# Mixing the gathered expert rows of pass 1 on TensorE instead of VectorE

## The chip, the cores and the metric

One core of a Trainium2 chip runs the whole kernel. The metric is the device time of one execution in microseconds (us), the median of several. TensorE is called PE here, VectorE DVE, ScalarE ACT, GpSimd POOL and SyncE SP, as in the profile; SP, ACT and POOL also issue the DMAs.

## The reference, cut to what matters

The input `x` is 4 x 1024 tokens of 256 features, f32. Three layers with residuals:

```python
x = x + 0.5 * ffn(layernorm(x))      # mixture of experts
x = x + attn(layernorm(x))           # attention by a cumulative sum
x = x + 0.5 * ffn(layernorm(x))      # the same experts again
```

`ffn` takes the softmax of 64 router logits, the 8 largest for each token, divides them by their sum, and adds the outputs of these 8 experts (256 to 2 x 64, silu(g) * u, back to 256) times these weights, plus a gated shared expert. `attn` has r = sigmoid(x Wr), k, v; a cumulative sum over time of k * v / scale, times scale and r; a mean and variance over all of a batch entry's tokens and features; and a last product with Wo.

```python
top_vals, top_idx = lax.top_k(probs, 8)
top_vals = top_vals / sum(top_vals)
out[token] = sum_k top_vals[token, k] * expert[top_idx[token, k]](h[token])   # + shared
```

## The kernel before, in words

**Passes.** The two expert layers are cut into four passes, n = 0 to 3: n = 0 and 1 are the first layer for batch entries 0, 1 and 2, 3; n = 2 and 3 the second layer for the same. A pass has 2048 tokens, 16 tiles (`HT_TILES`) of 128. The residual stream `X` stays in SBUF.

**One pass.** `route` computes logits and the shared expert; `top_k`, `rank`, `slots`, `table` (DVE, with short matmuls) give every token 8 slots in a list sorted by expert (`idx`), `weights` their weights `w8` (the factor 0.5 of the layer is in them). POOL then scatters the normalised rows into `z_sorted` in DRAM with 128 indirect DMAs (`scatter`, L518: 16 tiles, 8 slots each). A block of 192 positions of 128 slots runs the experts: rows come in by ACT's queue (`load_rows`), PE transposes them, multiplies by `wgu` (L1070) and `wdn` (L1091), and the results go to `e_out` in DRAM. `wdn` is loaded by SP for each group of four positions and has three slots. POOL fetches the results with 128 indirect DMAs (`gather`, L535) into `gat`, four slots of four rows, and `combine` (L764) on DVE adds them to `X`: one step ("tile", n, j, c) for each tile j and half c, four instructions, each multiplying a gathered row by its weight and adding `X`, each waiting for the one before.

**Order.** Passes 0 and 1 share one run of blocks, and so do 2 and 3. All engines walk the same list from `schedule()`, each in order, and each does its part of a step. Between the two runs stands the middle stage: the list `early` begins with the attentions of entries 0 and 1, whose steps alternate (`half_first`, `attend_steps`), then `routes(2)` for entries 0 and 1 and the attention of entry 2, and `spread` puts the 32 tile steps of pass 1 evenly between them, from the ninth step on. Behind the list come the attention and the routing of entry 3, `weights`, and the second run. POOL walks its own list: gather 0, gather 1, scatter 2, scatter 3. Scatter 2 needs `idx` of pass 2; a gather needs that `combine` has read the slot four steps back.

**Attention steps.** "za" normalises two tiles on ACT and transposes them on PE (L1104), "kv" and "r" are matmuls of 512 columns (L1114) with DVE scaling and scanning (L807 to L824) and a tanh on ACT (L627), "gn_mean" and "gn_var" the statistics, ACT applies them (L632), and "wo" is the last product (L1133), added to `X` by DVE (L847). In "route" steps PE transposes (L1143), multiplies by the router's and the shared expert's weights (L1164, L1150), ACT reads L660 and L666, DVE L859, L868 and L872.

**Banks.** There are eight banks of PSUM. `bank_uses` gives each product a bank and a number in that bank's sequence; `take` waits until the uses before it are read, `ready` until this one is written. In the middle stage S0, S1, ZA and ZB serve the attentions (the one of entry 0 uses GU, HT, EA, EB instead), and the routes of passes 2 and 3 use EA, EB, GU, HT.

## Time and profile before

| what | us |
|---|---|
| median of 3 runs | 1786.85 |
| lowest and highest | 1774.04, 1789.85 |
| the profiled execution: its time | 1796.02 |
| its span, first to last instruction | 1794.2 |

| engine | busy us | share |
|---|---|---|
| PE | 1151.9 | 64% |
| DVE | 895.2 | 50% |
| ACT | 543.4 | 30% |
| POOL | 1046.5 | 58% |

The mean granted clock of PE is 0.809 of full. A row of a timeline has the start in us, the length in us, the engine and line, the operation, the output and inputs, how many instructions are merged, and in brackets how long the engine was idle before and what ended that. A row of waits has who waited for whom, the total in us, how many times, and the longest. The chain of waits is followed back from the last instruction; its shares say which lines set the end of a stretch. A busy share alone doesn't.

### The profile page before, as it was taken

Reading aid. Unit: us, or ns where it says so; the run is one execution under the profiler, and the core shown is the slowest. Engines: PE = TensorE matmul, PEld = TensorE weight load, DVE = VectorE, ACT = ScalarE, POOL = GpSimd, SP = SyncE. Lnnn points to the kernel's source line nnn. Section 1 sums busy time; section 2 is a strip of 40 time slices with the busy share of each in tenths; the row PEclk is TensorE's granted clock in tenths of the full one; section 3 lists DMA queues with packets and bytes.
Section 4 is the critical chain, followed back from the end, with each engine's and each line's share of the span. In section 5 each row is a group of like instructions: output and inputs, shape, how many; then the busy total and the mean of one; then the engine's idle time right before and its main releaser. Section 6 shows DMA issues by size and latency. Waiting matters only on the chain.

```text
span 1794.2 us, 27198 instructions
## 1 busy us (share of the span) xinstructions
PE 1151.9 (64%) x7648; PEld 935.9 (52%) x7656; DVE 895.2 (50%) x2467; ACT 543.4 (30%) x1081; POOL 1046.5 (58%) x1041
## 2 busy tenths in 40 slices
PE   5305439889988888574574653598899878880000
PEld 4204327677877777333433432477688767770000
DVE  5663353223345556687787676233233545552333
ACT  4203214334544444311420312244344433430000
POOL 2277777770047664565475777777600766626776
PEclk8656659999999999786686776799999998995555
DMA  9969989998999999442344434799989999983333
GB/s 391 422 256 362 381 304 323 370 336 293 321 336 340 353 342 336 160 138 88 103 127 135 146 109 144 255 389 347 366 282 314 348 353 345 334 298 124 113 111 105
DMA packets 170828, 479.89 MB, mean 267 GB/s; under 512 B 34304, under 2 KB 104384, under 8 KB 141888
## 3 DMA queue, kind: packets, MB, share of 16 engines
q1 hardware_dynamic: 105984, 218.04, 33.7%
q0 software_dynamic: 50880, 159.45, 25.7%
q10 hardware_dynamic: 13824, 100.67, 16.7%
q8 instruction: 71, 1.16, 0.3%
q14 instruction: 69, 0.57, 0.1%
HBM read 247.34 MB, written 230.69 MB: 266 GB/s over the span
## 4 chain that ended last, share of the span: by engine, by line
PE 31%; POOL 22%; DMA 17%; issue 12%; DVE 9%; SPq 8%; ACT 2%; POOLq 0%; ACTq 0%; DVEq 0%
POOL z_sorted L518 14%; PE bank L1070 12%; DMA wdn<-in_w_dn_dram 12%; POOL gat L535 8%; PE bank L1091 8%; SPq L393 6%; PE bank L1055 5%; DMA e_out<-eo 2%; DVE X L764 2%; PE bank L1114 2%; PE bank L1164 1%; PE bank L1079 1%; DVE bn L784 1%; DMA gat<-e_out,idx 1%; DMA rows<-z_sorted 1%
## 5 line engine op out<-in xcount | busy, mean ns | idle before, releaser
L535 POOL DMA_INDIRECT gat<-e_out,idx x512 | 524.9, 1025 | 510.8 <-issue 343.6
L518 POOL DMA_INDIRECT z_sorted<-gat,idx x448 | 444.7, 993 | 202.6 <-issue 136.2
L1070 PE MATMUL bank<-wgu,zT 128*128 x3072 | 420.2, 293 | 13.0 <-DVE hid L742 7.9
L1070 PEld LDWEIGHTS bank<-wgu,zT 128*128 128x128 f32 x3072 | 383.3, 203 | 82.8 <-issue 82.8
L764 DVE SCALAR_TENSOR_TENSOR X<-gat,w,X 128x256 f32<-128x256 f32 x512 | 248.2, 485 | 138.1 <-DMA gat<-e_out,idx 124.1
L1091 PE MATMUL bank<-wdn,hT 64*128 64x256 f32 x1536 | 231.7, 422 | 93.7 <-DMA wdn<-in_w_dn_dram 69.5
L753 DVE COPY eo<-bank 128x512 f32<-128x512 f32 x192 | 132.7, 691 | 269.3 <-PE bank L1091 169.2
L578 ACT ACTIVATE zT<-bank 128x512 f32<-128x512 f32 x384 | 209.0, 597 | 91.6 <-PE bank L1055 83.1
L1055 PE MATMUL bank<-ident,rows 128*128 128x128 f32 x1536 | 202.4, 275 | 42.0 <-DMA rows<-z_sorted 42.0
L1091 PEld LDWEIGHTS bank<-wdn,hT 64*128 64x128 f32 x1536 | 142.8, 195 | 136.1 <-issue 121.0
L588 ACT ACTIVATE eo<-bank 128x512 f32<-128x512 f32 x192 | 114.8, 598 | 287.6 <-PE bank L1091 181.0
L742 DVE TENSOR_TENSOR hid<-sg,bank 128x256 f32<-128x256 f32 x192 | 80.5, 419 | 239.3 <-ACT sg L570 230.4
L1055 PEld LDWEIGHTS bank<-ident,rows 128*128 128x128 f32 x1536 | 177.2, 143 | 42.5 <-issue 42.5
L570 ACT ACTIVATE sg<-bank 128x256 f32<-128x256 f32 x192 | 73.7, 384 | 256.0 <-PE bank L1070 242.6
L735 DVE COPY hT<-bank 128x256 f32<-128x256 f32 x192 | 81.3, 424 | 33.2 <-PE bank L1079 30.7
L1143 PE MATMUL bank<-ident,zr 128*128 128x128 f32 x96 | 22.6, 381 | 93.9 <-ACT zr L593 92.3
L518 POOL DMA_INDIRECT z_sorted<-eo,idx x64 | 66.7, 1042 | 27.1 <-issue 19.2
L1079 PE MATMUL bank<-ident,hid 128*128 128x128 f32 x384 | 73.3, 273 | 0.1
L1164 PE MATMUL bank<-rw,zT 128*128 128x193 f32 x256 | 69.2, 433 | 0.0
L1143 PEld LDWEIGHTS bank<-ident,zr 128*128 128x128 f32 x96 | 16.2, 196 | 99.7 <-ACT zr L593 98.2
L1114 PE MATMUL bank<-rows,wa 128*128 128x512 f32 x144 | 67.7, 619 | 0.8 <-DVE rows L807 0.8
L593 ACT ACTIVATE zr<-X,shift,rstd 128x256 f32<-128x256 f32 x56 | 29.9, 595 | 106.4 <-DVE shift L791 73.4
(160 smaller groups left out, 939.3 us busy)
## 6 DMA issues: line engine op xcount, KB each, us to landing
rows<-z_sorted ACTq DMA_DIRECT2D x96, 1024.0 KB
e_out<-eo SPq DMA_DIRECT2D x96, 1024.0 KB
wdn<-in_w_dn_dram SPq DMA_DIRECT2D x768, 64.0 KB
z_sorted<-eo POOLq DMA_DIRECT2D x12, 2048.0 KB, 37.2
z_sorted<-eo SPq DMA_DIRECT2D x12, 2048.0 KB, 29.2
wgu<-in_w_gu_dram SPq DMA_DIRECT2D x8, 1024.0 KB, 19.6
gat<-e_out,idx POOLq DMA_INDIRECT x512
z_sorted<-gat,idx POOLq DMA_INDIRECT x448
```

The lines of the kernel that those rows point to most:

```text
L393: sp.dma_start(wdn[(j % 2) * I:(j % 2 + 1) * I, g % 3, j // 2, :], w_dn[bass.ds(e[j], 1)].rearrange("o i c -> (o i) c")).then_inc(wdn_in[g ...
L518: pool.indirect_dma_start(z_sorted[n % 2], bass.IndirectOffsetOnAxis(idx[:, n % 2, j, k:k + 1], 0), scatter_from(n, j, j + 1).rearrange("p ...
L535: pool.indirect_dma_start(gat[:, slot * HALF_K + r, :], None, e_out[n % 2], bass.IndirectOffsetOnAxis(idx[:, n % 2, j, k:k + 1], 0), bound ...
L578: nc.scalar.activation(zT[:, 2 * k:2 * k + 2, :, :].rearrange("p j k t -> p (j k t)"), bank[(ZA, ZB)[k]][:], ACT.Copy).then_inc(free, 1)
L588: nc.scalar.activation(eo[:, g // 2 % 2, b:b + QB - 1:2, :], bank[EA][:].rearrange("p (j c) -> p j c", j=2), ACT.Copy).then_inc(ea_used, 1)
L753: nc.vector.tensor_copy(eo[:, g // 2 % 2, b:b + QB - 1:2, :], bank[EB][:].rearrange("p (j c) -> p j c", j=2)).then_inc(eb_used, 1)
L764: ins = nc.vector.scalar_tensor_tensor(out=X[:, t, :], in0=gat[:, i % 4 * HALF_K + r, :], scalar=w8[:, n % 2, j, k:k + 1], in1=X[:, t, :], ...
L1055: mm = nc.tensor.transpose(bank[(ZA, ZB)[k]][:, (j * KC + kc) * P:(j * KC + kc + 1) * P], rows[:, g // 2 % 2, QB * (g % 2) + 2 * k + j, kc ...
L1070: mm = nc.tensor.matmul(bank[GU][:, j * P:(j + 1) * P], zT[:, j, kc, :], wgu[:, kc * P:][:, bass.ds(e[j], P)], start=(kc == 0), stop=(kc = ...
L1079: mm = nc.tensor.transpose(bank[HT][:, a * P:(a + 1) * P], hid[:, g % 2, 2 * a:2 * a + 2, :].rearrange("p j i -> p (j i)"), ident[:])
L1091: mm = nc.tensor.matmul(bank[(EA, EB)[j % 2]][:, a * D:(a + 1) * D], hT[half, g % 2, a, :], wdn[half, g % 3, a, :], start=True, stop=True)
L1114: mm = nc.tensor.matmul(dst[:], wa[:, w, kc, m * P:(m + 1) * P], zTa(b, c)[:, kc, :], start=(kc == 0), stop=(kc == KC - 1))
```

## The change

In pass 1 the weighted sum of a tile is made on PE. For every tile step ACT multiplies the 128x128 identity `ident` by the weight of each token (a column of `w8`), four times (`scale_ident`), into `diag`, which lies in the three slots of `wdn`. PE then multiplies these four diagonal matrices with the four gathered rows and accumulates in bank ZB (`mix`); the second half of a tile goes on in the same accumulation, so eight products make one tile. DVE adds the bank to `X` once for each tile (`take_mixed`). The waits on `combined` are replaced accordingly: POOL's `gather`, ACT's reuse of `diag` and SP's loads wait for the matmul that has read the buffer, `ln_a` for the add, and `halves` corrects the counts of passes 2 and 3. Passes 0, 2 and 3 keep `combine`. As ZB now belongs to the mix, the fourth "za" and the fourth "wo" go to S0 and every "r" to ZA. The order of steps is as it was.

```diff
--- before.py
+++ after.py
@@ -165,18 +165,18 @@
     for step in schedule():
         kind = step[0]
         if kind == "za":
-            claim(step, pick(step[1], (S0, S1, ZA, ZB)[2 * step[2] + step[3]]))
+            claim(step, pick(step[1], (S0, S1, ZA, S0)[2 * step[2] + step[3]]))
         elif kind == "kv":
             claim(("k",) + step[1:], pick(step[1], S0))
             claim(("v",) + step[1:], pick(step[1], S1))
         elif kind == "r":
-            claim(step, pick(step[1], (ZA, ZB)[step[3]]))
+            claim(step, pick(step[1], ZA))
         elif kind == "gn_mean":
             claim(step, pick(step[1], S1))
         elif kind == "gn_var":
             claim(step, pick(step[1], S0))
         elif kind == "wo":
-            claim(step, pick(step[1], (S0, S1, ZA, ZB)[step[2]]))
+            claim(step, pick(step[1], (S0, S1, ZA, S0)[step[2]]))
         elif kind == "route":
             n, h, s = step[1:]
             early = n < 2
@@ -193,6 +193,8 @@
             claim(("total",) + step[1:], HT)
         elif kind == "table":
             claim(step, HT)
+        elif kind == "tile" and step[1] == 1 and step[3] == 0:
+            claim(("mix", step[2]), ZB)
         elif kind == "begin":
             before[step[1]] = list(taken)
     return uses, before
@@ -293,6 +295,7 @@
             return eo[:, 1, 2 * i:2 * i + 2, :] if b else zr[:, i, :, :]
 
         zt = zT[:, :, :, :].rearrange("p j k t -> p (j k t)").rearrange("p (a c) -> p a c", a=2)
+        diag = wdn[:, :, :, :].rearrange("p g a (h m) -> p g (a h) m", m=P)
         scales = nc.dram_tensor("scales", (2, KC, P, T), F32).ap()
 
         full = [sem(f"full{i}") for i in range(8)]
@@ -310,6 +313,7 @@
         scattered = [sem(f"scattered{j}") for j in range(HT_TILES)]
         gathered = [sem(f"gathered{p}") for p in range(4)]
         combined = sem("combined")
+        scaled_ident, mixed = sem("scaled_ident"), sem("mixed")
         gate_read = sem("gate_read")
         ex_in, ex_done = sem("ex_in"), sem("ex_done")
         mask_done, eb_done, tab_done, idx_done = sem("mask_done"), sem("eb_done"), sem("tab_done"), sem("idx_done")
@@ -353,6 +357,16 @@
                 return zr[:, p % 2, :, :]
             return gat[:, h * TILES + 2 * p:h * TILES + 2 * p + 2, :]
 
+        def read_by_mix(eng, i):
+            if i % 2:
+                k, at = uses[("mix", i // 2)]
+                eng.wait_ge(full[k], at + 1)
+            else:
+                eng.wait_ge(mixed, i // 2 + 1)
+
+        def halves(i):
+            return i if i <= 2 * HT_TILES else i - 2 * HT_TILES
+
         def take(eng, key):
             k, i = uses[key]
             if i:
@@ -401,7 +415,7 @@
                              eo[:, g % 2, :, :]).then_inc(eo_out[g % 2], GOLD)
 
             def store_out(j, n):
-                sp.wait_ge(combined, 2 * (n * HT_TILES + j + 1))
+                sp.wait_ge(combined, halves(2 * (n * HT_TILES + j + 1)))
                 t = (n % 2) * HT_TILES + j
                 sp.dma_start(out[t // TILES, (t % TILES) * P:(t % TILES + 1) * P, :], X[:, t, :]).then_inc(stored, GOLD)
 
@@ -454,8 +468,8 @@
                                 sp.wait_ge(scattered[j], TOPK * GOLD * n)
                         elif h == 0:
                             sp.wait_ge(eo_out[0], GOLD * OCTS)
-                        if h or n % 2:
-                            sp.wait_ge(combined, 2 * (n // 2) * 2 * HT_TILES)
+                        if n > 2 or (n == 2 and h):
+                            consumed(sp, ("mix", HT_TILES - 1))
                         t = ((n % 2) * HB + h) * TILES
                         sp.dma_start(scatter_from(n, h * TILES, (h + 1) * TILES),
                                      z_rows[t * P:(t + TILES) * P, :].rearrange("(t p) c -> p t c", p=P)).then_inc(z_back[h], GOLD)
@@ -481,6 +495,8 @@
                         sp.wait_ge(scaled, i)
                         load_scale(0, *r_order[i])
                 elif kind == "begin":
+                    if step[1] == 2:
+                        read_by_mix(sp, 2 * HT_TILES - 1)
                     load_down(step[1], 0)
                 elif kind == "quad":
                     n, q = step[1:]
@@ -528,8 +544,10 @@
                     if i < 4:
                         for r in range(HALF_K):
                             pool.wait_ge(scattered[slot * HALF_K + r], TOPK * GOLD * scatters)
-                    if n * 2 * HT_TILES + i >= 4:
-                        pool.wait_ge(combined, n * 2 * HT_TILES + i - 3)
+                    if n == 1 and i >= 4:
+                        read_by_mix(pool, i - 4)
+                    elif n * 2 * HT_TILES + i >= 4:
+                        pool.wait_ge(combined, halves(n * 2 * HT_TILES + i - 3))
                     for r in range(HALF_K):
                         k = c * HALF_K + r
                         pool.indirect_dma_start(gat[:, slot * HALF_K + r, :], None, e_out[n % 2],
@@ -665,6 +683,17 @@
                         consumed(act, prev)
                     nc.scalar.activation(s_sg[:], cols[:, :, E + 1:E + 1 + I], ACT.Silu).then_inc(gate_read, 1)
 
+            def scale_ident(j, c):
+                i = 2 * j + c
+                if i == 0:
+                    act.wait_ge(eb_full, PAIR_Q)
+                if i >= 3:
+                    read_by_mix(act, i - 3)
+                for r in range(HALF_K):
+                    k = c * HALF_K + r
+                    ins = nc.scalar.activation(diag[:, i % 3, r, :], ident[:], ACT.Copy, scale=w8[:, 1, j, k:k + 1])
+                ins.then_inc(scaled_ident, 1)
+
             def scale_tables(m):
                 if m == 0:
                     act.wait_ge(const_in[4], GOLD)
@@ -690,6 +719,8 @@
                     nc.scalar.activation(logit[:], logit[:], ACT.Exp).then_inc(ex_done, 1)
                 elif kind == "scale":
                     scale_tables(step[1])
+                elif kind == "tile" and step[1] == 1:
+                    scale_ident(*step[2:])
                 elif kind == "begin":
                     n = step[1]
                     if n == 2:
@@ -753,12 +784,17 @@
                 nc.vector.tensor_copy(eo[:, g // 2 % 2, b:b + QB - 1:2, :],
                                       bank[EB][:].rearrange("p (j c) -> p j c", j=2)).then_inc(eb_used, 1)
 
+            def take_mixed(j):
+                src, free = ready(dve, ("mix", j))
+                t = HT_TILES + j
+                nc.vector.tensor_tensor(X[:, t, :], X[:, t, :], src[:, 0:D], ALU.add).then_inc(free, 1)
+
             def combine(n, j, c):
                 t = (n % 2) * HT_TILES + j
                 i = n * 2 * HT_TILES + 2 * j + c
                 dve.wait_ge(gathered[i % 4], HALF_K * GOLD * (i // 4 + 1))
                 if c:
-                    dve.wait_ge(combined, i)
+                    dve.wait_ge(combined, halves(i))
                 for r in range(HALF_K):
                     k = c * HALF_K + r
                     ins = nc.vector.scalar_tensor_tensor(out=X[:, t, :], in0=gat[:, i % 4 * HALF_K + r, :],
@@ -795,7 +831,10 @@
             def attend(step):
                 kind, b = step[0], step[1]
                 if kind == "ln_a":
-                    dve.wait_ge(combined, 2 * (b + 1) * TILES)
+                    if b < HB:
+                        dve.wait_ge(combined, 2 * (b + 1) * TILES)
+                    else:
+                        consumed(dve, ("mix", (b - HB + 1) * TILES - 1))
                     layer_stats(b, attend_stats(b)[0])
                     nc.vector.memset(carry[:, b % 2, :], 0.0)
                 elif kind == "kv":
@@ -1027,6 +1066,9 @@
                     weights(*step[1:])
                 elif kind == "scale":
                     scale_tables(step[1])
+                elif kind == "tile" and step[1] == 1:
+                    if step[3]:
+                        take_mixed(step[2])
                 elif kind == "tile":
                     combine(*step[1:])
                 elif kind == "quad":
@@ -1165,6 +1207,16 @@
                                                   rw[:, kc, :], start=(kc == 0), stop=(kc == KC - 1))
                     mm.then_inc(done, 1)
 
+            def mix(j, c):
+                i = 2 * j + c
+                pe.wait_ge(scaled_ident, i + 1)
+                pe.wait_ge(gathered[i % 4], HALF_K * GOLD * ((2 * HT_TILES + i) // 4 + 1))
+                dst, done = take(pe, ("mix", j)) if c == 0 else (bank[ZB], full[ZB])
+                for r in range(HALF_K):
+                    mm = nc.tensor.matmul(dst[:, 0:D], diag[:, i % 3, r, :], gat[:, i % 4 * HALF_K + r, :],
+                                          start=(c == 0 and r == 0), stop=(c == 1 and r == HALF_K - 1))
+                mm.then_inc(done if c else mixed, 1)
+
             def rank(n, h):
                 pe.wait_ge(mask_done, n * HB + h + 1)
                 dst, done = take(pe, ("rank", n, h))
@@ -1200,6 +1252,8 @@
                     route(*step[1:])
                 elif kind == "rank":
                     rank(*step[1:])
+                elif kind == "tile" and step[1] == 1:
+                    mix(*step[2:])
                 elif kind == "table":
                     table(step[1])
                 elif kind == "begin":
```

## Rows read from the trace of the kernel before

**Rows 1.** Waits of POOL, 732 to 959 us: total us, times, longest; then its timeline:

```profile
POOL gat L535 <- DVE X L764: 47.2, 11, 10.6
...
734.11 1.00 POOL L535 DMA_INDIRECT gat<-e_out,idx  x1 [0.30 <-issue]
...
958.91 1.01 POOL L518 DMA_INDIRECT z_sorted<-eo,idx  x1 [7.93 <-DVE idx L936]
```

**Rows 2.** Chain of waits and timeline (DVE, PE), 1115 to 1145 us:

```profile
1129.37 2.42 DMA z_sorted<-gat,idx
...
1116.07 0.34 DVE L946 TENSOR_SCALAR tab<-bank 1x192 int32<-1x192 f32 x1 [0.98 <-PE bank L1188]
...
1139.75 1.94 PE L1055 MATMUL bank<-ident,rows 128*128 128x128 f32 x8 [23.71 <-DMA rows<-z_sorted]
```

**Rows 3.** Busy us of each engine (instructions), PE clock, DMA share, GB/s, by stretch:

```profile
844.40:903.00 58.60, 31.53 (x117) 24.86 (x119) 43.60 (x174) 23.91 (x55) 28.45 (x28) 0.66 0.33 99
903.00:941.00 38.00, 27.32 (x96) 14.43 (x94) 32.65 (x86) 7.12 (x17) 29.05 (x28) 0.90 0.46 132
...
733.00:959.00 226.00, 137.61 (x442) 83.44 (x444) 175.13 (x496) 53.57 (x117) 135.32 (x129) 0.76 0.40 117
```

**Rows 4.** Groups by line, DVE, 733 to 959 us: busy, mean ns, idle before:

```profile
L764 DVE SCALAR_TENSOR_TENSOR X<-gat,w,X 128x256 f32<-128x256 f32 x116 | 56.2, 485 | 3.4
```

**Rows 5.** Shares of the chain of waits by line, stretches 733, 816.5, 844.4, 903, 941:

```profile
by line: PE bank L1114 20.2%; DVE X L764 11.4%; DMA hs_b<-scales 7.1%; issue 7.0%; DVE rows L812 6.2%; DMA inv_b<-scales 5.8%; ACT eo L593 4.9%; DVE rows L822 3.4%; DVE rows L810 3.3%; PE bank L1104 3.2%; DVE bn L784 2.9%; DVE rows L807 2.5
...
by line: PE bank L1133 46.5%; DVE X L764 13.9%; ACT ks L632 8.5%; DVE X L847 7.1%; issue 4.7%; PE bank L1121 4.3%; DVE gst L833 2.0%; DVE newt L778 1.9%; DVE gst L779 1.8%; DVE newt L776 1.8%; DVE gst L841 1.5%; DVE bn L784 1.5%; DVE gst L8
...
by line: PE bank L1164 15.3%; DVE bn L784 13.6%; PE bank L1150 8.9%; PE bank L1143 6.7%; PE bank L1104 5.5%; issue 4.7%; ACT zr L593 3.6%; ACT eo L593 3.6%; DVE mv L787 3.3%; PE bank L1156 2.8%; DVE newt L778 2.7%; DVE newt L776 2.7%; DVE r
...
by line: DVE X L764 20.5%; PE bank L1114 13.6%; DVE rows L812 6.8%; issue 5.9%; DVE X L859 5.5%; DVE ks L887 4.1%; DVE rows L822 3.7%; DVE rows L810 3.7%; DVE rows L820 3.5%; PE bank L1164 3.5%; DVE rows L807 3.4%; DVE top L882 3.0%; PE ban
```

**Rows 6.** Instructions of L859: ns least/median/most, first and last start:

```profile
L859 DVE SCALAR_TENSOR_TENSOR X<-bank,th,X x64: 473/480/485, 32.0 to 1095.1; 128x256 f32<-128x256 f32 x64
```

**Rows 7.** Timeline of PE, 816 to 845 us: start, us, instructions, idle before:

```profile
827.15 3.78 PE L1133 MATMUL bank<-wa,ks 128*128 128x256 f32 x8 [6.90 <-ACT ks L632]
834.76 1.89 PE L1133 MATMUL bank<-wa,rows 128*128 128x256 f32 x8
841.67 1.89 PE L1133 MATMUL bank<-wa,rows 128*128 128x256 f32 x8
```

**Rows 8.** Instructions of L666 and L593 on ACT; its timeline at 827 us:

```profile
L666 ACT ACTIVATE s_sg<-bank x32: 266/272/278, 21.4 to 1091.1; 128x128 f32<-128x128 f32 x32
...
L593 ACT ACTIVATE zr<-X,shift,rstd x56: 586/595/611, 135.3 to 1083.0; 128x256 f32<-128x256 f32 x56
...
827.67 2.38 ACT L632 ACTIVATE rows<-rows,aff 128x1024 f32<-128x1024 f32 x2 [0.57 <-DVE aff L842]
```

**Rows 9.** Timeline of PE at 817 us:

```profile
816.81 0.59 PE L1121 MATMUL bank<-gst,mean_w 128*128 128x1 f32 x2 [18.77 <-DVE gst L827]
```

**Rows 10.** Busy us and PE clock of ten-microsecond slices; timeline of PE in them:

```profile
805.00:815.00 10.00, 0.00 (x0) 0.00 (x0) 8.19 (x14) 0.60 (x1) 5.33 (x4) 0.50 0.35 107
885.00:895.00 10.00, 3.97 (x12) 2.59 (x12) 8.48 (x37) 3.71 (x8) 2.12 (x3) 0.50 0.07 22
905.00:915.00 10.00, 9.41 (x39) 6.17 (x39) 7.77 (x21) 3.15 (x11) 7.57 (x9) 1.00 0.38 106
...
868.60 2.04 PE L1150 MATMUL bank<-sd,s_hT 64*128 64x256 f32 x4 [5.07 <-DVE X L859]
```

**Rows 11.** Timelines of PE and DVE, 903 to 936 us:

```profile
903.95 0.63 PE L1104 MATMUL bank<-ident,eo 128*128 128x128 f32 x4
904.95 1.13 PE L1150 MATMUL bank<-sd,s_hT 64*128 64x256 f32 x4
923.54 8.83 PE L1114 MATMUL bank<-rows,wa 128*128 128x512 f32 x16
...
935.14 0.68 DVE L876 TENSOR_REDUCE row_max<-lm 128x8 f32<-128x512 f32 x1
```

## The prediction, made before the result was known

> **What bounds the kernel now.** I went from wide to narrow. The table of 40 slices puts the lowest PE share between the two expert blocks, so I asked for the waits of POOL there. The second gather of pass 1 starts at 734.11 us, the first 1.3 before it, and its first scatter of pass 2 at 958.91 us; in between it sat 47.2 us waiting for L764, the VectorE combine, and the first scatter waited 7.93 us for the slot table `idx` from VectorE [rows 1]. From 958.91 us on POOL issues scatters back to back, the last of 128 lands at 1131.8 us, the rows load follows, and PE, idle for 23.7 us, starts block 2 with it [rows 2]. So whatever moves that table moves everything behind it one for one. The edit touches nothing after that but three tiles and a few banks, and the table that PE needs besides is ready at 1116.4 us against 1139.75 us [rows 2]: that stretch has slack.
>
> The question is thus the 226 us from 733 to 959. VectorE is busy for 175.1 of them, PE 137.6, ACT 53.6, POOL 135.3 [rows 3]. The 116 combine instructions there take 56.2 us, 485 ns each, four to a step of 2.04 us [rows 4]. By share VectorE bounds the window. The chain of waits says something narrower: L764 is 11.4% of the chain in 733 to 816.5 (9.5 us), 13.9% of 27.9 us (3.9), under 2.7% of 58.6 us from 844.4 to 903 (it isn't among the lines shown: taken as 0), 20.5% of 38 us (7.8); from 941 to 959 one step of it is left before the slot table, 1.9; 23.1 us in all. A line of TensorE leads in three of the four stretches shown [rows 5]. The engines work in order and hand single pairs of tiles to each other.
>
> **What the change costs by itself.** Removed: 128 combine instructions, 32 steps. Added to VectorE: 16 adds of one bank of 256 columns; a VectorE instruction of that size with a bank and `X` as inputs takes 480 ns [rows 6], 16 x 0.48 = 7.7 us. Added to PE: 32 steps of 4 matmuls 128x128 by 256 columns of f32, which the trace shows as 8 instructions. L1133 has that form: groups of 8 start 1.73 us apart at the full clock (four from 834.76 to 841.67), and take 3.78 us where the clock is at half [rows 7]. 32 steps are 55 us at 2.4 GHz and up to 121 at 1.2. Added to ACT: 128 scalings of the identity, 128x128. The trace has none; below it lies a 128-column read of a bank (272 ns), above it the 256-column scaling out of SBUF (595 ns); two 1024-column ones take 2.38 us, some 1235 ns each, which gives 0.83 ns a column, so 490 ns [rows 8]. Neighbours overlap by 0.1 us (two of 595 ns in 1.08), so a step is 4 x 0.39 + 0.1 = 1.65 us, ends 0.8 and 2.1. ACT has 172 us idle, so the sum is covered; it counts only where PE has caught up with it.
>
> The other edits. `ZB` holds the mix alone, so `r` has one bank: its next matmul waits for a tanh of 0.6 us, and two `kv` matmul groups of 1.7 us each stand before it, so 0, at most 2 us in all; the fourth `za` and `wo` share a bank with the first: 0, at most 1 us each in three attentions. POOL's slots come free by PE now: never later than PE reads them, and it needs 167 us for all 128 gathers at 1.0 + 0.30 us each [rows 1], so a gain only if all else gets there. SP's new waits (`zin`, block 2's first weights) are for a mix long past: 0. DMA traffic is the same.
>
> **What lies on the path.** I walked the order of steps (fixed by `spread`: 32 tile steps, one in every three or four) against the trace, stretch by stretch.
> A, 733 to 816.5, ten steps. PE works through to 798.0 (816.81 - 18.77), then it is idle for 18.8 us until VectorE is through [rows 9]. Ten mixes are 17.3 us: they fill the gap, PE takes VectorE's place. Nine stand before its last `r`: 798.0 + 15.6, less some 3 us of its waits for ACT that they fill, is 810.6, and a tanh (0.6) and VectorE's last instructions behind it, some 2.8, end at 814.0: -2.5. Ends -9.5 (all hidden) and +7.8 (17.3 - 9.5).
> B, 816.5 to 844.4. `wo` is one run of PE, 827.15 to 843.4, and VectorE's combines fit beside it. Three mixes stand in the middle of it: 3 x 1.73, 0.8 for a scaling that ACT can only do behind L632, which ends at 830.05 [rows 8], and 2.0 as the clock is still at half for one of them: +8.0. The chain that VectorE holds here they take over. Ends +4 (that chain gone) and +12 (all at half clock).
> C, 844.4 to 903, routing. L764 isn't on the chain, nothing to gain. Of the eight mixes three fall into PE's waits; five, those of (7,1), (8,1), (9,1), (10,0), (10,1), stand before matmuls for which VectorE or ACT waits. One, in the slice of 885 to 895 us at half clock [rows 10], costs 3.8, four 1.8: +11.0. Ends 8.7 and 18.9 (five at either spacing).
> D, 903 to 941. PE is busy 27.3 of 38 us at a clock of 0.90, VectorE 32.7 [rows 3], and it is the stretch where L764 leads the chain. VectorE loses 7.8 of chain; PE gains four mixes, 6.9. From 903.95 to the end of the `kv` ahead of `top_k` (923.54 + 12 x 0.43) PE has 24.8 us, 2.1 of them idle [rows 11]; 22.7, 6.9, 1 of waits and VectorE's 2.1 behind them are 32.7 against the 31.2 between 903.95 and 935.14: +1.5. Ends -7.8 and +6.9.
> E, 941 to 959: one combine before the slot table goes, -1.9; the mix is done by then.
> Sum +16.1 us. Against it stands what denser matmuls do to the clock: it is at 0.66 in C, and about 18 us of PE pieces on the chain run at half, as 1.13 at 904.95 against 2.04 at 868.60 for the same four [rows 3, 7, 10, 11]; all of them at full clock would give 9 back, I take half, -4.5. **Forecast: +11.6 us**, 1807.6 against the profiled 1796.0 (span 1794.2 and 1.8 around it). The median is 9.2 us below that execution, so 1798. Alone it would range from +3 to +22: 1790 to 1809.
>
> The VectorE page (VectorE: DVE Perf Modes, "The TRN2 errata") has ScalarE pay a fixed cost on each small SBUF source, 350 cycles for 128 columns; 1.2 GHz makes that an estimate of 0.29 us, 37 us for 128 and not my 50, by the Trainium skill. The sum stays, as ACT is not its bound.
>
> **The rivals.**
> 1. Faster: VectorE's order is the bound. The 23.1 us on the chain go, some 2 us of new adds come, and PE's 55 us vanish in its 88 idle us of the window: -21, 1766. For it: VectorE 77% busy, POOL waiting for L764 for 47.2 us. Against: C's empty share. Its floor is the gathers' own 167 us: slot table near 910, -49, 1738. The Trainium skill (Perfetto Trace Analysis, "Identifying Performance Opportunities") says that unloading the most-contended engine is what helps in general, which would be this case.
> 2. About the same: the clock. It was at 0.50 in the gap of 18.8 us and around 890 us, where PE was busy 4 of 10 us, and at 1.00 in 905 to 915, where it was busy 9.4 [rows 9, 10]. If the mixes keep it up, all 9 us come back and C costs 8.7: -2.5 + 8.0 + 8.7 + 1.5 - 1.9 - 9 = +5, 1792. The Trainium skill (TensorE: Matmul & The Clock Gate, Part 1) states that the low clock is the default and activity releases it; by that rule, the trace agrees, with 0.50 in the gap and 1.00 in the dense slice.
> 3. Slower: the mixes run at half clock, because they come one at a time between waits. Place: B and C; price 3.78 each: 12.1 + 18.9 - 2.5 + 1.5 - 1.9 and nothing given back: +28, 1815. It decides if more than half of the mixes of B and C take over 3 us. For it: C's clock of 0.66. Against: PE gets busier by a third.
>
> **How the numbers follow.** Forecast 0.42, rival 1 0.20, rival 2 0.15, rival 3 0.23. One per cent (18 us, 1769 to 1805) is about what a measurement of this kernel can tell from no change. Faster by more: rival 1, 0.20 (what of it falls short of 18 is made up by the forecast's lower tail). Slower by more: rival 3 and the forecast's upper quarter, 0.23 + 0.11 = 0.34. Same: 0.31 + 0.15 = 0.46. The range 1762 to 1822 takes in rival 1 near its price, and rival 3 with 6 us for the bank waits and ACT's upper end; the gathers' floor is left out.
>
> **What would show it.** Right: first scatter of pass 2 some 12 us later than 958.91, `wo` of attentions 0 and 1 lasting 24 us and not 16, PE at 190 us or more of the window, waits of VectorE on PE at several times their former size, POOL waiting for PE where it waited for L764. Wrong: VectorE still without waits and the scatter at 940 or before (rival 1); L1133 and L1164 always at full clock (rival 2); mixes at 3.8 us (rival 3). It would all be void if block 2 no longer started with the last scatter.

## The result and the profile after

The changed kernel took 1819.04 us (median of 4, 1808.90 to 1830.31) against 1784.8 us: ratio 1.0202, 95% interval 1.0125 to 1.0279. Timed again it came to 1819.83 us, 1.0224 (1.0157 to 1.0291). It is slower by about 2%, some 35 us, clear of the noise. Its profiled execution is the fastest of the first four, span 1807.0 us, only 12.8 more than the span of before, and a reader who compares these two spans is misled; the window tells why.

The page of the changed kernel, busy us of each engine:

```profile
span 1807.0 us, 27754 instructions
PE 1202.9 (67%) x7912; PEld 975.2 (54%) x7912; DVE 842.5 (47%) x2355; ACT 580.3 (32%) x1209; POOL 1038.1 (57%) x1041
```

VectorE lost 53 us, PE gained 51, ACT 37: the work moved as the diff says.

The window from the first gather of pass 1 to the first scatter of pass 2, timeline of POOL, and SP's queue just before its end:

```profile
726.55 0.99 POOL L553 DMA_INDIRECT gat<-e_out,idx  x1 [28.91 <-DMA e_out<-eo]
...
986.76 1.01 POOL L534 DMA_INDIRECT z_sorted<-eo,idx  x1 [11.30 <-DMA eo<-z_rows]
```

```profile
980.22 0.37 SPq L474 DMA_DIRECT2D eo<-z_rows  x1
```

It lasts 260.2 us, against 226.1 from 732.81 to 958.91 [rows 1]: +34.1, as much as the measured loss. The rest of the profiled execution was 21.3 us shorter, 6.3 ahead of the window and 15.1 behind it, in blocks that the change doesn't touch. The last thing that the first scatter waits for is here not the slot table, ready at 984.1, but the load of the normalised rows, which SP issues behind the scale loads of the last `r`. Before, the scatter started 0.6 us after its table (958.33 and 958.91), here 2.6 us, so the load holds it for 2.0 us.

The same window by stretch: busy us of each engine, the granted PE clock, DMA share, GB/s; the marks are the first gather, the first `gn_mean` matmul, the end of the last `wo`, the first `rank` matmuls of either half (L1227).

```profile
726.50:818.90 92.40, 71.03 (x209) 40.62 (x209) 47.91 (x100) 29.97 (x84) 53.95 (x53) 0.87 0.39 119
818.90:852.00 33.10, 26.44 (x105) 22.51 (x106) 11.96 (x46) 9.41 (x20) 18.09 (x19) 0.78 0.24 73
852.00:922.60 70.60, 45.19 (x180) 34.53 (x180) 30.66 (x147) 33.41 (x87) 29.06 (x30) 0.78 0.27 85
922.60:970.90 48.30, 40.40 (x148) 24.84 (x147) 25.62 (x70) 12.93 (x38) 25.16 (x26) 0.93 0.32 96
...
726.50:986.80 260.30, 193.98 (x678) 128.58 (x678) 129.20 (x402) 87.47 (x233) 129.95 (x129) 0.84 0.33 101
```

Against [rows 3] VectorE is down from 175.1 to 129.2 us, PE up from 137.6 to 194.0, ACT from 53.6 to 87.5, and no engine is busy for more than 75% of the window. The bound isn't an engine but their order. Who waited, in the window (total us, times, longest; POOL, PE, DVE):

```profile
POOL gat L553 <- PE bank L1216: 87.4, 24, 12.3
```

```profile
PE bank L1216 <- ACT wdn L694: 31.7, 15, 4.0
```

```profile
DVE X L790 <- PE bank L1216: 35.0, 10, 6.7
```

L694 is the scaling, L1216 the mix, L790 the add. POOL waited 47.2 us for the combine [rows 1] and waits 87.4 for the mix. PE sits 31.7 us before a mix because the identity isn't scaled. (The expectations below say 16 waits and 38.6 us: a sixteenth, of 6.9 us, ends at 993.2, behind the first scatter, and costs the window nothing.) One of the 15 cases, timeline of ACT, PE and DVE:

```profile
749.86 0.60 ACT L645 ACTIVATE r_s<-bank 128x512 f32<-128x512 f32 x1 [8.62 <-PE bank L1156]
...
750.36 1.27 ACT L694 ACTIVATE wdn<-ident,w 128x128 f32<-128x128 f32 x4
...
751.67 1.99 PE L1216 MATMUL bank<-gat,wdn 128*128 128x256 f32 x8 [1.85 <-ACT wdn L694]
...
753.71 0.42 DVE L790 TENSOR_TENSOR X<-X,bank 128x256 f32<-128x256 f32 x1 [0.64 <-PE bank L1216]
```

ACT had been idle for 8.62 us, waiting for PE's `r`. It reads that, and only then scales: the tile step stands behind the `r` step in its order too. PE, which has just finished that `r`, waits for a product of ACT that needed nothing from it. VectorE's add waits for PE in turn.

### The profile page after: what moved, and what is told of

Read it like the earlier page. It is cut to its first block, busy times and chain, and to the rows that moved or that the text cites. A ratio compares the mean times of both kernels' runs of the same rounds, so it can differ in the third digit from the quotient of the medians.

```text
span 1807.0 us, 27754 instructions
## 1 busy us (share of the span) xinstructions
PE 1202.9 (67%) x7912; PEld 975.2 (54%) x7912; DVE 842.5 (47%) x2355; ACT 580.3 (32%) x1209; POOL 1038.1 (57%) x1041
## 4 chain that ended last, share of the span: by engine, by line
PE 37%; POOL 22%; DMA 12%; issue 11%; SPq 7%; DVE 6%; ACT 3%; POOLq 0%; DVEq 0%; ACTq 0%
POOL z_sorted L534 14%; PE bank L1112 13%; POOL gat L553 8%; PE bank L1133 8%; DMA wdn<-in_w_dn_dram 7%; SPq L407 6%; PE bank L1097 5%; PE bank L1216 3%; PE bank L1156 2%; DMA e_out<-eo 2%; DMA rows<-z_sorted 1%; PE bank L1121 1%; PE bank L1206 1%; DVE bn L820 1%; ACT wdn L694 1%
## 5 line engine op out<-in xcount | busy, mean ns | idle before, releaser
L553 POOL DMA_INDIRECT gat<-e_out,idx x512 | 518.7, 1013 | 527.5 <-issue 330.4
L1112 PEld LDWEIGHTS bank<-wgu,zT 128*128 128x128 f32 x3072 | 379.4, 201 | 79.3 <-issue 79.3
L1133 PE MATMUL bank<-wdn,hT 64*128 64x256 f32 x1536 | 226.4, 414 | 82.0 <-DMA wdn<-in_w_dn_dram 39.0
L800 DVE SCALAR_TENSOR_TENSOR X<-gat,w,X 128x256 f32<-128x256 f32 x384 | 186.2, 485 | 125.3 <-DMA gat<-e_out,idx 115.0
L1133 PEld LDWEIGHTS bank<-wdn,hT 64*128 64x128 f32 x1536 | 139.8, 191 | 123.9 <-issue 107.4
L1216 PE MATMUL bank<-gat,wdn 128*128 128x256 f32 x256 | 80.4, 470 | 38.7 <-ACT wdn L694 38.6
L1216 PEld LDWEIGHTS bank<-gat,wdn 128*128 128x128 f32 x256 | 57.6, 233 | 60.4 <-ACT wdn L694 48.5
## 6 DMA issues: line engine op xcount, KB each, us to landing
z_sorted<-eo POOLq DMA_DIRECT2D x12, 2048.0 KB, 37.3
```

The lines of the kernel that those rows point to most:

```text
L553: pool.indirect_dma_start(gat[:, slot * HALF_K + r, :], None, e_out[n % 2], bass.IndirectOffsetOnAxis(idx[:, n % 2, j, k:k + 1], 0), bound ...
L800: ins = nc.vector.scalar_tensor_tensor(out=X[:, t, :], in0=gat[:, i % 4 * HALF_K + r, :], scalar=w8[:, n % 2, j, k:k + 1], in1=X[:, t, :], ...
L1112: mm = nc.tensor.matmul(bank[GU][:, j * P:(j + 1) * P], zT[:, j, kc, :], wgu[:, kc * P:][:, bass.ds(e[j], P)], start=(kc == 0), stop=(kc = ...
L1133: mm = nc.tensor.matmul(bank[(EA, EB)[j % 2]][:, a * D:(a + 1) * D], hT[half, g % 2, a, :], wdn[half, g % 3, a, :], start=True, stop=True)
L1216: mm = nc.tensor.matmul(dst[:, 0:D], diag[:, i % 3, r, :], gat[:, i % 4 * HALF_K + r, :], start=(c == 0 and r == 0), stop=(c == 1 and r == ...
```

## Experiments

All comparisons are of that window, first gather of pass 1 to first scatter of pass 2, and of its five stretches (A to E as in the prediction), read at the same marks in each trace. Ratios are to the kernel before, with 95% intervals; the late add and the doubled scaling have only two executions each. The versions shift the line numbers: the mix is L1216, L1220 or L1224 in them, the add L790 or L794, the scaling L694 or L698.

| kernel | window | A | B | C | D | E | ratio |
|---|---|---|---|---|---|---|---|
| before | 226.1 | 84.0 | 26.8 | 58.4 | 40.0 | 17.0 | 1 |
| before, again | 223.8 | 82.7 | 26.1 | 57.8 | 39.6 | 17.6 | |
| changed | 260.2 | 92.3 | 33.1 | 70.6 | 48.4 | 15.8 | 1.0202 (1.0125 to 1.0279) |
| changed, again | 260.0 | 92.3 | 33.1 | 70.6 | 48.4 | 15.7 | 1.0224 (1.0157 to 1.0291) |
| scaling one step ahead | 237.0 | 82.1 | 32.6 | 63.9 | 40.1 | 18.3 | 1.0073 (1.0035 to 1.0110) |
| no scaling | 237.8 | 81.2 | 33.5 | 64.5 | 40.1 | 18.4 | 1.0132 (1.0071 to 1.0192) |
| before with the new banks | 225.6 | 83.9 | 26.5 | 58.1 | 39.7 | 17.2 | 1.0002 (0.9965 to 1.0039) |
| changed, one matmul of four | 242.6 | 86.3 | 26.8 | 66.5 | 44.0 | 19.0 | 1.0070 (1.0041 to 1.0099) |
| ahead, one matmul of four | 219.2 | 78.7 | 26.6 | 61.9 | 35.3 | 16.8 | 0.9975 (0.9936 to 1.0015) |
| ahead, add one step later | 250.3 | 91.5 | 32.6 | 67.4 | 41.3 | 17.5 | 1.0177 (1.0121 to 1.0234) |
| scaling done twice | 287.6 | 105.8 | 34.3 | 82.8 | 48.9 | 15.7 | 1.0381 (1.0294 to 1.0467) |
| tiles 1, 3, 12 on PE | 221.8 | 81.4 | 26.0 | 57.7 | 40.0 | 16.7 | 0.9955 (0.9919 to 0.9990) |
| tiles 1, 3, 4, 13 on PE | 216.1 | 79.3 | 25.8 | 57.7 | 37.8 | 15.4 | 0.9988 (0.9952 to 1.0023) |
| the same, again | 217.3 | 79.2 | 27.2 | 56.5 | 37.3 | 17.1 | 0.9954 (0.9921 to 0.9987) |

**Scaling one step ahead.** At tile step i ACT scales for step i + 1; the three slots of `diag` allow it.

```diff
-                    scale_ident(*step[2:])
+                    i = 2 * step[2] + step[3]
+                    if i == 0:
+                        scale_ident(0)
+                    if i + 1 < 2 * HT_TILES:
+                        scale_ident(i + 1)
```

> The changed kernel, but ACT scales the identity for the next tile step, not for its own, so the four ACTIVATEs of L694 no longer stand between PE's last product and its mix. Window from the first gather of pass 1 to the first scatter of pass 2: 226 us before, 260 us changed. Theory 1 (the scaling, placed behind ACT's reads of what PE has just made, is what the prediction missed): PE's 16 waits for L694 (38.6 us) go to under 5 us, the window falls by 15 to 20 us to about 242, the time to about 1802. Theory 2 (PE's own 32 mixes in its order are all of it): the waits move elsewhere, the window stays above 255 us, the time at about 1815.

Measured: 237.0 us, 23.2 less than the changed kernel. PE's waits for the scaling are gone from the longest of its waits; what heads them now are ACT's normalising and VectorE's statistics, the same two that headed them before the change (20.2 and 28.5 us there):

```profile
PE bank L1150 <- ACT eo L611: 19.2, 5, 10.6
PE bank L1167 <- DVE gst L870: 11.0, 3, 5.1
PE bank L1150 <- ACT zr L611: 9.7, 2, 8.0
```

Theory 1 gave 242 and the time 1802; the median was 1798.2. Not an instruction was removed, only the place of 128 in one engine's order was changed.

**No scaling at all.** PE sums with the plain identity, so the mixed rows of pass 1 are unweighted sums.

```diff
-                    mm = nc.tensor.matmul(dst[:, 0:D], diag[:, i % 3, r, :], gat[:, i % 4 * HALF_K + r, :],
+                    mm = nc.tensor.matmul(dst[:, 0:D], ident[:], gat[:, i % 4 * HALF_K + r, :],
```

> The changed kernel with the scaling left out: PE multiplies the gathered rows by the plain identity, ACT does no L694, so the sum of pass 1 is unweighted. Theory 1: all of ACT's part of the loss goes, window 238 to 242 us, little better than with the scaling one step ahead. Theory 2: window above 255 us. What is left over the 226 us of before is the price of the matmuls, the bank waits and VectorE's waits for the mix together.

237.8 us, the same as with the scaling ahead. So one step of lead hides the scaling wholly; its 50 us of work cost nothing there and 23 where the change put it. The ratio 1.0132 is higher than 1.0073, but the intervals overlap and the windows agree; it comes from four executions, two of them near 1814 us and two at 1783.79 and 1796.14.

**Scaling done twice.** Each of the first 27 steps also scales into the idle half of `eo`. (A version that did so in all 32 steps, into a spare tile, didn't fit into SBUF and gave no result.)

```diff
+                    if i < 27:
+                        nc.scalar.activation(twice[:, i % 3 * HALF_K + r, :], ident[:], ACT.Copy, scale=w8[:, 1, j, k:k + 1])
```

> The changed kernel with each scaling of the first 27 tile steps done twice, the first into a tile that nobody reads: ACT's order gets 1.2 us more in each of these steps, in sum 32 us of over 150 idle. Theory 1 (the scaling is on the path where it stands): as many steps as now make PE wait (16) or more pay 1.2 us, window 260 plus 17 to 28, some 281. Rival (ACT's idle time covers it, the 23 us that moving it gave came from something else): window 260 to 264.

```profile
PE bank L1220 <- ACT wdn L698: 49.2, 17, 4.9
```

287.6 us, +27.4 for 27 x 1.2 = 32 us of added work: some 85% of it reached the end, though ACT had 173 of 260 us idle in the changed kernel. PE's waits for the scaling rose from 31.7 to 49.2 us; where the other 10 us went was not followed. Theory 1 stands, and steps beyond the 15 pay too, as 27.4 us is 23 steps' worth.

**The banks alone,** on the kernel before.

```diff
-            claim(step, pick(step[1], (ZA, ZB)[step[3]]))
+            claim(step, pick(step[1], ZA))
```

(and S0 for the fourth za and wo)

> The kernel before with the bank map of the changed one alone: every r in ZA, the fourth za and wo in S0; VectorE still combines. Theory 3 (the narrower banks hold PE up): window 5 us or more over 226, time 5 us or more over before. The prediction's 0 to 2 us for r and at most 1 us for each za and wo: window 226 to 230, time within 0.3% of before.

225.6 us and 1.0002. Each stretch is within 0.3 us of one or the other profile of before. Theory 3 falls, as far as it can be told without the mixes in the order; the prediction's 0 holds.

**One matmul of four,** with the scaling where the change has it, and with it one step ahead. Three of the four gathered rows of a step are left out of the sum; they are still gathered and scaled for.

```diff
-                for r in range(HALF_K):
+                for r in (HALF_K - 1,):
                     mm = nc.tensor.matmul(dst[:, 0:D], diag[:, i % 3, r, :], gat[:, i % 4 * HALF_K + r, :],
-                                          start=(c == 0 and r == 0), stop=(c == 1 and r == HALF_K - 1))
+                                          start=(c == 0), stop=(c == 1 and r == HALF_K - 1))
```

> The changed kernel with one matmul of four in each mix (three of the four gathered rows of each step are left out of the sum); scaling, waits and order as in the changed kernel. Theory 2 (PE's matmul time is the price): 32 steps lose 1.3 us each at full clock, of which some 22 stand on the path: window 25 to 30 us shorter, near 232. Theory 1: the scaling still holds PE up, the window loses only 10 to 15 us, about 247, and PE's waits for L694 stay at 35 us or more.

> Scaling one tile step ahead and one matmul of four in each mix (three of four gathered rows left out). If PE's matmul time makes the last 11 us, the stretches wo (32.6 us) and routing (63.9) fall back to about 28 and 59 and the window to 226 to 229. If it is the coupling through one bank and the extra waits, the window stays above 234.

242.6 us, 17.6 under the changed kernel, and 219.2, 17.8 under the version with the scaling ahead. The two costs add up and don't hide each other; the first run lies between the two theories' numbers, since both were partly right, and PE's waits for the scaling stay in it, 34.5 us. (Its profile is of its longest execution, 1812.89 us, but it is long outside the window: 736.6 us ahead and 831.8 behind.) With the cheap mix and the scaling ahead the window is even 6.9 us under before, 4.6 under its second profile:

```profile
732.50:951.70 219.20, 150.38 (x505) 94.63 (x506) 127.84 (x399) 88.22 (x237) 136.10 (x128) 0.80 0.41 120
```

So the loss splits: 226.1 - 6.9 (VectorE relieved, less one matmul in each step) + 17.8 (the other three matmuls) + 23.2 (the scaling's place) = 260.2. The last two terms were each taken with and without the other (17.6 and 17.8; 23.2 and 23.4); the first is what is left, and holds the one matmul and any clock effect with it. I had expected 226 to 229 for the second run, having taken the relief of VectorE for nothing; it is there, mostly in A (78.7) and D (35.3), where the combine held 9.5 and 7.8 us of the chain [rows 5].

**The add behind VectorE's next step.** With the scaling ahead, and the add taken only after the next step that has work for VectorE.

```diff
+                if owed and (worked or kind in ("tile", "ln_a", "zin")):
+                    take_mixed(owed.pop())
+                worked = kind in ("kv", "r", "gn_mean", "gn_var", "wo", "route", "top", "rank", "slots", "ln_f")
...
-                        take_mixed(step[2])
+                        owed.append(step[2])
```

> Scaling one tile step ahead (window 237.0 us there), and VectorE adds the mixed bank to X not in the tile's own step but behind its next step with work, so it no longer sits waiting for the mix (19.0 us over 9 waits with the scaling ahead). Theory 4 (VectorE's wait for the mix is what keeps the last 11 us): window 230 or less. Rival (the mixes' own time in PE's order is the rest, VectorE's waits are only its shadow): window within 2 us of 237, VectorE's waits move to the lines behind.

250.3 us, 13.3 worse; both theories missed. VectorE no longer waits for the mix, but PE waits for VectorE, since the one bank is free only after the add, and so does everything behind it in PE's order:

```profile
PE bank L1154 <- ACT eo L611: 18.2, 5, 9.4
PE bank L1171 <- DVE gst L870: 11.1, 3, 5.1
PE bank L1224 <- DVE X L794: 10.5, 6, 2.9
```

VectorE's 17.5 us of waits for the mix in the window (with the scaling ahead) were the cheaper side. A second bank for the odd tiles might take both away; all eight are in use there, and this wasn't tried.

**Both kernels once more.** No edit.

> The kernel before, profiled once more, for how far its stretches agree from run to run. If the window is the kernel's own, it is 226 within 1 us, while the blocks before and behind it, which wait for weights from DRAM, differ by several us. If the 15 us by which the part behind the window was shorter in the changed kernel's profile belong to the change, that part is 835 us here again.

> The changed kernel, profiled and timed once more. Window 260 within 1 us; ratio to before within 1.013 to 1.028, by the window alone 1.019. If the part behind the window is shorter by the change it is 820 us again; if it varies by itself it falls anywhere between 815 and 840.

The changed window came to 260.0 us with the same five stretches to 0.1 us, the one of before to 223.8, 2.3 less than the first (I had said within 1). The part behind the window was 835.3 and 825.2 us for before, 820.2 and 818.4 for the changed kernel, and 817.8 to 835.3 over all versions, which all share it; those with every tile of pass 1 on PE reach from 818.4 to 832.3 by themselves. It varies by itself, so the 15.1 us by which it flattered the changed kernel's profile need not be the change's. The numbers of this section are good to some 2 us where a stretch depends on before.

**A division of the work.** Only some tiles go to PE, with the scaling one step ahead; SP also issues the load of the normalised rows at `top_k`.

```diff
+ON_PE = (1, 3, 12)
...
-        elif kind == "tile" and step[1] == 1 and step[3] == 0:
+        elif kind == "tile" and step[1] == 1 and step[3] == 0 and step[2] in ON_PE:
             claim(("mix", step[2]), ZB)
...
-                elif kind == "zin":
+                elif kind == "zin" and step != ("zin", 2, 0) or step == ("top", 2, 1):
```

> Only tiles 1, 3 and 12 are mixed on PE (two in the attention stretch, where PE had 18.8 us idle, one in the stretch where the combine led the chain), scaling one tile step ahead, the other 13 stay with VectorE; SP loads the normalised rows of pass 2 for the first scatter already behind its top_k step. Theory: 12 combine instructions of 24 stand on the chain, VectorE loses 12.2 us and gains 3 adds, PE's 10 us fall into its gaps: window 218 to 222 against 226, time 4 to 8 us (0.2 to 0.4%) under before. Rival (PE pays in order for whatever VectorE is spared, as in the all-PE versions): window 225 to 230, time as before.

221.8 us, within the 218 to 222, and 1779.34 us: ratio 0.9955, its interval just clear of 1. A gained 2.6 us, D nothing: tile 12 stood where PE works without a pause, which is the likely reason, read from the order and not tested by itself. So tile 12 went back, and tiles 4 and 13 came, which stand where PE waits anyway:

```diff
-ON_PE = (1, 3, 12)
+ON_PE = (1, 3, 4, 13)
```

> As the version with tiles 1, 3 and 12 on PE (window 221.8), but tiles 1, 3, 4 and 13: tile 4 is mixed where PE is through with the first two attentions and idle for 18.8 us, tile 13 where PE waits for top_k (9.5 us), and tile 12, whose stretch gained nothing (40.0 against 40.0), goes back to VectorE. Theory (a mix costs nothing where PE waits in its order anyway): 4 us more off the chain, window 217 to 219. Rival (what could be gained by sharing is gained): 221 to 223.

> The version with tiles 1, 3, 4 and 13 on PE once more, timed again, since its window fell from 226.1 or 223.8 to 216.1 us but its first ratio, 0.9988 with 0.9952 to 1.0023, can't tell 8 to 10 us from none. If the window is what counts, ratio about 0.995 and the window 216 within 1 us; if something behind the window gives it back, ratio 0.999 to 1.001 again and the part behind the window longer than the 820 to 835 us of the others.

```profile
941.59 1.01 POOL L540 DMA_INDIRECT z_sorted<-eo,idx  x1 [7.63 <-DVE idx L985]
```

Windows of 216.1 and 217.3 us, A at 79.3 and 79.2, D at 37.8 and 37.3, 6.5 to 10 us under before; the second window missed my 216 within 1. All eight mixes of the first of them ran at full clock, 1.89 us. Timed twice: 0.9988 (0.9952 to 1.0023) and 0.9954 (0.9921 to 0.9987), medians 1775.71 and 1779.07. This agrees with the 0.4 to 0.6% that the window gives, but the timing alone can't tell it from the version with three tiles. By the window either is slightly faster than before; by the timing two of the three intervals are just clear of 1. All are some 40 us faster than the changed kernel. How much of the gain is the earlier load was not separated by a run of its own, but the traces bound it. In the first profile of before the table was the last wait [rows 1]; in the second it was ready at 951.85 and the first scatter waited for the load, to 952.88. As the scatter starts 0.6 us after the table where it is the last wait, the load cost some 0.4 us there. With tiles 1, 3, 4 and 13 on PE the last scale load was issued at 935.01; the row load, in its old place 0.43 us behind it, would have let the scatter start 6.5 to 6.9 us after its issue, as in the profiles of the kernel before (952.45 to 958.91, 945.99 to 952.88): near 942.1, against 941.59. By this estimate the earlier load gave under 1 us, and the tiles the rest.

## Why the prediction was right, and where it wasn't

Slower was the right side of the forecast, and the measured 1819 lies in the range, but beyond the forecast's own 1790 to 1809; the move was +34 us for a forecast of +11.6, and slower by more than one per cent had only 0.34. That the time fell inside the range is luck in part: its upper end, 1822, was rival 3's price and 6 us for the bank waits and a longer scaling, and none of these made the loss. The window was the right place, and the rule that what moves the table moves the rest held, with the amendment that here the row load came after the table, ready at 984.1, and let the scatter start at 986.76.

| stretch | priced | changed | with the scaling ahead |
|---|---|---|---|
| A | -2.5 | +8.3 | -1.9 |
| B | +8.0 | +6.3 | +5.8 |
| C | +11.0 | +12.2 | +5.5 |
| D | +1.5 | +8.4 | +0.1 |
| E | -1.9 | -1.2 | +1.3 |
| clock | -4.5 | (in the stretches) | (in the stretches) |
| sum | +11.6 | +34.1 | +10.9 |

**The step that failed is the pricing of the scaling:** "ACT has 172 us idle, so the sum is covered; it counts only where PE has caught up with it", and then 0.8 us in B and nothing anywhere else. PE had caught up in 15 of the steps in the window. The term measured 23.2 us: A and D missed by 10.8 and 6.9, and C met its price only because the scaling's 6.7 us there stood in for what the mixes were over-priced by. The row that showed it was at hand, in the waits of ACT in the window of before:

```profile
ACT r_s L627 <- PE bank L1114: 57.4, 8, 12.2
```

ACT had waited for `r` from PE 8 times, 57.4 us in all, the longest of its waits; so whatever stands behind such a read in ACT's order starts after PE is done, and PE's next step needs it. I priced ACT by its idle sum, which is the mistake of a busy share under another name.

**Price of one scaling.** The lengths of L694, least, median, most:

```profile
L694 ACT ACTIVATE wdn<-ident,w x128: 384/390/442, 739.4 to 995.1; 128x128 f32<-128x128 f32 x128
```

390 ns against my 490, and four in 1.27 us against 1.65. The estimate of 0.29 us from the Trainium skill's page (VectorE: DVE Perf Modes, "The TRN2 errata") is nearer to the start-to-start distance, (1.27 - 0.39) / 3 = 0.29 us, than my 0.39. Neither would have changed the error: the cost was the place, not the length.

**PE's price.** L1216 takes 379 ns a record like L1133, and a step 1.73 us start to start at full clock, as taken from [rows 7]. With the scaling ahead the sum over the stretches is +10.9 for my +11.6, but its parts don't agree, so that agreement is partly luck. C cost half of what I charged, and of its 5.5 us only 2.0 went when three of the four matmuls were left out (63.9 to 61.9); what holds the other 3.5 was not separated. E came to +1.3 for my -1.9. The row load, which I had at 0, held the scatter for 2.0 us of it: the table was ready at 968.9, the scatter started at 971.49. The -4.5 for the clock stands in no stretch by itself, and no run separates it. B, three mixes inside a run of `wo`, was near: +6.3 and +5.8 for +8.0.

**The rivals.** Rival 1 (VectorE's order is the bound, -21) fell: VectorE lost 46 us of work in the window and the end moved the other way. The relief is real and can be bought where PE is free, 6.5 to 10 us with four tiles and the earlier row load together. The Trainium skill (Perfetto Trace Analysis, "Identifying Performance Opportunities") says that improving the most-contended engine is what helps in general; by that rule this change should have helped, and this trace disagrees. The engine that took the work holds more of the chain: in A the mix has 23.1% and its scaling 7.6%, where the combine had 11.4% [rows 5]. Rival 2: the clock did rise, from 0.76 to 0.84 in the window, to 0.78 in C, more than nothing and less than full, as I had assumed, with PE busier by 41% and not by the third that rival 3 named. Rival 3: of the twelve mixes of B and C five took over 3 us, one of them:

```profile
820.80 3.76 PE L1216 MATMUL bank<-gat,wdn 128*128 128x256 f32 x8
```

That is short of the half that would decide, and its +28 was near the truth by luck, for another reason. A rival that said "the scaling stands behind ACT's read of PE's last product" was missing.

**What I had said would show it.** `wo` at 24 us: from 830.36 to 852.0, 21.6. PE at 190 us or more: 194.0. VectorE's waits for PE at several times their size, POOL waiting for PE: both came. The first scatter 12 us later: 34 us later from the first gather.

## What to carry to other kernels

When work is moved to an engine with idle time, ask what that engine was waiting for in its own order when the new work comes up: an idle engine that waits for the one it is to serve hides nothing. Preparation that needs no fresh input is issued one step earlier than its use, before the read that blocks. And work moved between engines that hand each other single tiles is worth moving first at the steps where the receiver waits; here 4 of 16 tiles, with one load issued earlier, gave 6.5 to 10 us, and all 16 lost 11 even with the preparation out of the way.

## What the runs showed of the hardware

The stage between the blocks repeats closely: 260.2 and 260.0 us in the changed kernel, with five stretches equal to 0.1 us, 226.1 and 223.8 before, 216.1 and 217.3 with four tiles on PE. Meanwhile the rest of the same program, waiting for expert weights and rows from DRAM, lasts anything from 817.8 to 835.3 us behind the window over all the versions, which share that part. One pair of spans said +12.8 us where the timing says +34. For an edit in such a stage the stage's own marks in the trace are the better measure.

Small ScalarE scalings out of SBUF follow each other 0.29 us apart though each is 0.39 us long, where I had taken 0.39, a length of 0.49 less the overlap of 0.1 of the 256-column ones.
